# A two-layer vision network on one core: the second scan unrolled, with its decay sums in one batch

## The edit

The loops over the chunks are unrolled on all engines. The three sums of the decays are formed once for all 36 chunks, with one exponential for each kind, ahead of the first turn. The exponentials of a turn are written in place in PSUM, and `s_m` is formed from there. The spread decays `s_r` come from ScalarE, one copy for each head with a scale, and not from GpSimd; there is one buffer of them. The state is held as 48 rows of 384 and not 16 of 768, with zero rows in C and B that choose the half. The gate has three VectorE operations and not four. Loads are issued as their buffers come free, up to four turns ahead. The diff, cut to its core:

```diff
 HH = HEADS // 2
-B_AT, CUM, SUF, TOT, SMALL = P, P + NS, P + NS + HEADS, P + NS + 2 * HEADS, P + NS + 3 * HEADS
+TURNS = NQ * IMAGES
+LOW = 2 * NS
...
-            def load(q, b):
-                at = bass.ds(q * P + b * L, P)
-                sp.wait_ge(x_turned, free(q * 2 + b))
-                sp.wait_ge(yoff, q * 2 + b + CREDIT - 1)
...
+            for t in range(-2, TURNS):
+                if 0 <= t + 1 and t + 3 < TURNS:
+                    sp.wait_ge(yoff, t + 2)
+                    load_c(t + 3)
+                if 0 <= t and t + 2 < TURNS:
+                    sp.wait_ge(gated, t + 1)
+                    load_sz(t + 2)
+                if t + 4 < TURNS:
+                    sp.wait_ge(x_turned, t + 3)
+                    load_x(t + 4)
+                if 0 <= t:
+                    sp.wait_ge(added, t + 1)
+                    store(t)
+                    if t + 2 < TURNS:
+                        load_xin(t + 2)
...
-                a = dab[b][:, HEADS:2 * HEADS]
-                nc.tensor.matmul(psm[:, 0:P], bt[b][:, :], ctr[b][:, :], start=True, stop=True)
-                nc.tensor.transpose(psm[:, B_AT:CUM], bt[b][:, :], ident[0:NS, 0:NS])
-                nc.tensor.matmul(psm[:, CUM:SUF], upto[:, :], a, start=True, stop=True)
-                nc.tensor.matmul(psm[:, SUF:TOT], beyond[:, :], a, start=True, stop=True)
-                nc.tensor.matmul(psm[:, TOT:SMALL], ones[:, :], a, start=True, stop=True).then_inc(sums_ready, 1)
-            def decay(q, b):
-                turn = q * 2 + b
-                pe.wait_ge(r_ready, turn + 1)
-                pe.wait_ge(updated, turn + 1)
+                    nc.tensor.transpose(px[:, j // DC, (j % DC) * P:(j % DC + 1) * P], xc[b][:, j, :], ident[:, :])
+                nc.tensor.transpose(px[:, 0, D:D + NS], bt[b][:, :], ident[0:NS, 0:NS])
+                nc.tensor.matmul(px[:, 1, D:BANK], bt[b][:, :], ca[b][0:NS, :], start=True, stop=True).then_inc(x_turned, 1)
...
+            def sums():
+                pe.wait_ge(prepared, 2)
+                for j, tri in enumerate((upto, beyond, ones)):
+                    ins = nc.tensor.matmul(pd[:, j, 0:NT * HEADS], tri[:, :], da[:, :, HEADS:], start=True, stop=True)
+                ins.then_inc(summed, 1)
...
+            def decay(t):
+                pe.wait_ge(r_ready, t + 1)
+                if t == 0:
+                    pe.wait_ge(es_ready, 3)
+                else:
+                    pe.wait_ge(m_ready, t)
                 for j in range(3):
-                    ins = nc.tensor.matmul(pd[:, j, :], beyond[:, :], r[b][:, 4 * j:4 * j + 4, :], start=True, stop=True)
+                    ins = nc.tensor.matmul(pd[:, j, :], beyond[:, :], r[:, 4 * j:4 * j + 4, :], start=True, stop=True)
                 ins.then_inc(d_ready, 1)
...
+                for half, ct in enumerate((ca, cb)):
+                    ins = nc.tensor.matmul(px[:, half, 0:D], ct[b][:, :], state[b][:, :], start=True, stop=True)
                 ins.then_inc(yoff, 1)
-                pe.wait_ge(m_ready, ready(turn))
-                pe.wait_ge(added, free(turn))
...
-                                           start=True, stop=True)
+                    at = LOW - half * LOW
+                    ins = nc.tensor.matmul(ps[0:ROWS2, 0:D], bz[b][:, at:at + ROWS2], xde[b][:, half * D:(half + 1) * D],
+                                           start=half == 0, stop=half == 1)
                 ins.then_inc(ds_ready, 1)
...
+            for t in range(-2, TURNS):
+                if 0 <= t + 1 < TURNS:
+                    from_state(t + 1)
+                    within(t + 1)
+                    to_state(t + 1)
+                if t + 2 < TURNS:
+                    front(t + 2)
+                if t == -2:
+                    sums()
+                if t == 0:
+                    pe.wait_ge(wo_in, 16)
+                if t >= 0:
+                    turn_y(t)
+                if t + 2 < TURNS:
+                    decay(t + 2)
+                if t >= 0:
...
+                nc.scalar.copy(banks(xs[b][:, :]), px[:, :, 0:D])
+                nc.scalar.copy(bz[b][:, LOW:LOW + NS], px[:, 0, D:D + NS]).then_inc(x_copied, 1)
+            def decay_sums():
+                act.wait_ge(summed, 1)
+                nc.scalar.activation(es[:, :, :, :].rearrange("p a t h -> p a (t h)"), pd[:, 0:2, 0:NT * HEADS], ACT.Exp).then_inc(es_ready, 1)
+                for half in range(2):
+                    rows = slice(half * LOW, half * LOW + LOW)
+                    nc.scalar.activation(et[rows, :, :], pd[rows, 2, 0:NT * HEADS].rearrange("p (t h) -> p t h", h=HEADS)[:, :, half * HH:half * HH + HH],
+                                         ACT.Exp).then_inc(es_ready, 1)
...
+            def spread(t):
+                if t >= 1:
+                    act.wait_ge(d_ready, t)
+                else:
+                    act.wait_ge(prepared, 2)
+                    act.wait_ge(tri_in, 48)
+                tile = tile_of(t)
+                for h in range(HEADS):
+                    ins = nc.scalar.activation(r[:, h, :], upto[:, :], ACT.Copy, scale=da[:, tile, HEADS + h:HEADS + h + 1])
+                ins.then_inc(r_ready, 1)
+            def decays(t):
+                act.wait_ge(d_ready, t + 1)
+                nc.scalar.activation(pd[:, :, :], pd[:, :, :], ACT.Exp).then_inc(ex_ready, 1)
...
-                act.wait_ge(sums_ready, turn + 1)
-                nc.scalar.copy(gs[b][:, :], psm[:, 0:SMALL]).then_inc(gs_ready, 1)
-                act.wait_ge(gs_ready, turn + 2)
-                nc.scalar.activation(es[b][:, :], gs[b][:, CUM:SMALL], ACT.Exp).then_inc(es_ready, 1)
...
-                act.wait_ge(m_ready, turn + CREDIT)
-                nc.scalar.activation(ex[:, :, :].rearrange("p (j h) l -> p j (h l)", j=3), pd[:, :, :], ACT.Exp).then_inc(ex_ready, 1)
...
+            for t in range(-2, TURNS):
+                if t + 2 < TURNS:
+                    turn_x(t + 2)
+                if t == -2:
+                    spread(0)
+                    decay_sums()
+                if t >= 0:
+                    turn_y(t)
+                if 0 <= t + 1 < TURNS:
+                    root(t + 1)
+                if t + 2 < TURNS:
+                    decays(t + 2)
+                if t + 3 < TURNS:
+                    spread(t + 3)
...
-                                            upto[:, :].rearrange("p (a l) -> p a l", a=1).to_broadcast([P, HEADS, P]),
-                                            ALU.mult).then_inc(r_ready, 1)
-                    pool.wait_ge(x_copied, turn + 1)
-                    nc.gpsimd.tensor_tensor(xd1[b][:, :], xs[b][:, :], d1[:, :], ALU.mult).then_inc(xd_ready, 1)
-                    pool.wait_ge(xdt_ready, turn + 1)
...
+            def skip(t):
+                b = t % IMAGES
+                pool.wait_ge(x_copied, t + 1)
+                if t >= IMAGES:
+                    pool.wait_ge(skipped, t - 1)
+                nc.gpsimd.tensor_tensor(xd1[b][:, :], xs[b][:, :], d1[:, :], ALU.mult).then_inc(xd_ready, 1)
+            def decayed_x(t):
+                b = t % IMAGES
+                pool.wait_ge(xdt_ready, t + 1)
+                if t < IMAGES:
+                    pool.wait_ge(es_ready, 3)
+                else:
+                    pool.wait_ge(ds_ready, t - 1)
+                nc.gpsimd.tensor_tensor(by_head(xde[b]), by_head(xdt[b]), heads(es[:, 1, tile_of(t), :]), ALU.mult).then_inc(xde_ready, 1)
...
+                if t >= 1:
+                    dve.wait_ge(m_ready, t)
+                nc.vector.tensor_tensor(gm[:, :], px[:, 1, D:BANK], upto[:, :], ALU.mult).then_inc(gm_ready, 1)
+                dve.wait_ge(gm_ready, t + 1)
+                dve.wait_ge(ex_ready, t + 1)
+                nc.vector.tensor_tensor(m[:, :, :].rearrange("p (j h) l -> p j h l", j=3), pd[:, :, :].rearrange("p j (h l) -> p j h l", l=P),
+                                        gm[:, :].rearrange("p (a b l) -> p a b l", a=1, b=1).to_broadcast([P, 3, 4, P]),
                                         ALU.mult).then_inc(m_ready, 1)
...
-                sv = banks(state[b][:, :])
-                nc.vector.tensor_tensor(sv, sv, pd[0:NS, 0:2, 0:D], ALU.add).then_inc(updated, 1)
-                dve.wait_ge(xd_ready, turn + 1)
-                dve.wait_ge(combined, turn + 1)
-                chain(nc.vector.tensor_tensor(y[b][:, :], y[b][:, :], xd1[b][:, :], ALU.add))
+                nc.vector.tensor_tensor(by_head(state[b], HH), by_head(state[b], HH), heads(et[0:ROWS2, tile, :], ROWS2, HH),
+                                        ALU.mult).then_inc(decayed, 1)
+                dve.wait_ge(combined, t + 1)
+                dve.wait_ge(xd_ready, t + 1)
+                nc.vector.tensor_tensor(y[b][:, :], y[b][:, :], xd1[b][:, :], ALU.add).then_inc(skipped, 1)
+                dve.wait_ge(decayed, t + 1)
+                dve.wait_ge(ds_ready, t + 1)
```

(220 more changed lines are left out.)

147 lines of the change are left out of this document (53 added, 94 removed).

## What the kernel has to compute

```python
A_cumsum = jnp.cumsum(A, axis=-1)
L = jnp.exp(segsum(A))
Y_diag = jnp.einsum('bclhn,bcshn,bhcls,bcshp->bclhp', Cm, Bm, L, X)
decay_states = jnp.exp(A_cumsum[:, :, :, -1:] - A_cumsum)
states = jnp.einsum('bclhn,bhcl,bclhp->bchpn', Bm, decay_states, X)
...
decay_chunk = jnp.exp(segsum(A_last))
new_states = jnp.einsum('bhzc,bchpn->bzhpn', decay_chunk, states)
...
state_decay_out = jnp.exp(A_cumsum)
Y_off = jnp.einsum('bclhn,bchpn,bhcl->bclhp', Cm, states, state_decay_out)
Y = (Y_diag + Y_off).reshape(b, seqlen, h, p)
```

## The kernel as it stood

| what | us |
|---|---|
| time, median of 3 runs | 4668.57 (4665.06 to 4678.71) |
| the profiled execution's own time | 4678.97 |
| its span in the profile | 4677.2 |
| TensorE busy | 3797.6 (81%) |
| VectorE busy | 3277.4 (70%) |
| GpSimd busy | 2053.3 (44%) |
| ScalarE busy | 1843.2 (39%) |
| first instruction of the scan stage | 3753.12 |
| first multiply of the first turn's decays (GpSimd, L2153) | 3770.43 |
| the last two stores of the scan are issued from | 4467.37 |

### One profiled run, no edit

One profiled execution on the slowest core, in us unless ns is written; L12 is line 12 of the kernel. 1 busy time (PEld: TensorE's weight loads), 2 busy tenths in 40 slices (PEclk: granted clock), 3 DMA queues, 4 the chain that ended last, 5 costly groups with the idle time before them and its releaser, 6 DMA issues. The chain is left out here.

```text
span 4677.2 us, 53936 instructions
## 1 busy us (share of the span) xinstructions
PE 3797.6 (81%) x18180; PEld 2252.0 (48%) x18180; DVE 3277.4 (70%) x3830; ACT 1843.2 (39%) x2788; POOL 2053.3 (44%) x1233
## 2 busy tenths in 40 slices
PE   4677867787678767878689999999689868988968
PEld 3333433333333333345467777777445445555522
DVE  6899879987999699947633333333539967777765
ACT  4544454446444644412222222222356612222235
POOL 4299819982899279914500000000546633333300
PEclk9899979998899889988789999999899978888889
DMA  4176726672667056748776666666551222222121
GB/s 151 44 221 220 203 68 223 214 200 91 201 222 210 17 174 222 219 167 287 269 260 230 240 235 232 237 244 221 196 194 71 80 77 65 64 64 62 61 78 61
DMA packets 318303, 770.79 MB, mean 165 GB/s; under 512 B 39394, under 2 KB 168982, under 8 KB 314454
## 3 DMA queue, kind: packets, MB, share of 16 engines
q1 hardware_dynamic: 297094, 688.85, 45.5%
q0 software_dynamic: 16128, 66.07, 4.0%
q10 hardware_dynamic: 4944, 14.22, 0.8%
HBM read 615.45 MB, written 153.58 MB: 164 GB/s over the span
## 5 line engine op out<-in xcount | busy, mean ns | idle before, releaser
L825 POOL TENSOR_TENSOR c_cb<-c_h,c_cb 128x768 f32<-128x768 f32 x576 | 1027.9, 1811 | 32.3 <-DVE c_h L798 25.9
L719 PE MATMUL c_py<-c_cb,ss2d_ident 128*128 128x512 f32 (+1 forms) x2304 | 875.1, 514 | 4.5 <-POOL c_cb L825 4.1
L719 PEld LDWEIGHTS c_py<-c_cb,ss2d_ident 128*128 128x128 f32 x2304 | 424.6, 199 | 392.4 <-issue 336.3
L1673 POOL DMA_INDIRECT g_ye<-yd,l_yat x72 | 77.9, 1082 | 993.0 <-DVE g_eps L1588 972.8
L798 DVE TENSOR_TENSOR_SCAN c_h<-c_a,c_carry,c_pb 128x768 f32<-128x768 f32 x288 | 509.9, 1798 | 0.0
L1387 PE MATMUL m_ph<-m_xt,m_wt 128*128 128x256 f16 x4212 | 482.5, 274 | 4.1 <-DMA m_wt<-wsp 3.6
L740 ACT ACTIVATE c_a<-ss2d_dt,ss2d_aneg 128x768 f32<-128x768 f32 x432 | 402.5, 933 | 192.8 <-DVE c_h L798 170.3
L705 PE MATMUL c_pb<-ss2d_bc,ss2d_sel 96*64 96x512 bf16 (+3 forms) x1152 | 235.3, 356 | 288.9 <-DVE c_h L798 240.4
L1401 PE MATMUL m_py<-m_wt,m_hh 128*128 128x384 f16 x1872 | 462.7, 326 | 0.0
L1435 ACT ACTIVATE m_act_out<-m_ph,m_b 128x256 f32<-128x256 f32 x468 | 196.0, 470 | 656.9 <-PE m_ph L1387 656.9
L1387 PEld LDWEIGHTS m_ph<-m_xt,m_wt 128*128 128x128 f16 x4212 | 409.9, 98 | 57.3 <-issue 3.9
(11 more groups left out here) (321 smaller groups left out, 7143.0 us busy)
## 6 DMA issues: line engine op xcount, KB each, us to landing
m_wt<-wsp SPq DMA_DIRECT2D x78, 2304.0 KB, 8.5
c_cb<-cd SPq DMA_DIRECT2D x384, 384.0 KB, 4.1
c_cb<-cd SPq DMA_DIRECT2D x384, 192.0 KB, 3.8
c_bb<-cd SPq DMA_DIRECT2D x96, 384.0 KB, 5.1
xs<-a_zero SPq DMA_DIRECT2D x75, 384.0 KB, 4.5
c_bb<-cd SPq DMA_DIRECT2D x96, 192.0 KB, 4.4
o_wc<-in_wm POOLq DMA_DIRECT2D x24, 768.0 KB, 10.0
wsp<-o_ws POOLq DMA_DIRECT2D x24, 768.0 KB, 7.5
```

What stands on the lines that cost most here:

```text
L719: ins = nc.tensor.matmul(py[:, top:end], ident[:, :], cb[m % CBUFS][:, top:end], start=False, stop=n == NS - 1)
L825: nc.gpsimd.tensor_tensor(cb[m % CBUFS][:, :], h[m % HBUFS][:, :], cb[m % CBUFS][:, :], ALU.mult).then_inc(weighed, 1)
```

## Forecast, written ahead of the run

TensorE was taken to bound the scan: 15.1 us of work less 0.7 for the sums plus 0.4 for waits gives 14.8 a turn, against 19.2; over 35 turns 154 us saved, giving 4515 us, range 4480 to 4570.

## Measured

The edit saved 3.6% of the run time.

The kernel after the change took 4501.08 us in the median (4499.76 to 4509.1, 4 runs), the kernel before 4673.64 us in the runs beside them (4665.06 to 4679.14). The ratio is 0.9636, with a 95% interval of 0.9615 to 0.9657: 173 us less.

What follows compares the result with a forecast made beforehand.

Steps and rivals of the forecast that it cites:

- TensorE sets the pace: In the scan: TensorE bounds a turn of 19.2 us; its only long idle time is the wait for the chunk's loads.
- its own work in a turn is 15.1 us less the sums: TensorE's work in a quick scan turn: 9.22 + 5.88 = 15.1 us, and 14.4 without the three small sums.
- a turn without idle time becomes the rule: In the scan: loads issued turns ahead make turns like the quick one, with TensorE never idle for long, the rule.
- 1.9 for the wait: TensorE's wait for the chunk's loads before the transposes, 1.9 us a turn, removed by loads issued turns ahead.
- 0.7 for the sums: Three small sums taken out of TensorE's turn: about 0.7 us, estimated from 0.39 for one of three that overlap.
- 0.4 added for waits between the groups: In a scan turn: 0.4 us allowed for waits between the groups, bringing a turn from 14.4 to 14.8 us.
- VectorE's 4.5 us of waiting for the exponentials was slack: In a scan turn: VectorE's 4.5 us wait is slack behind TensorE's chain, not a second bound.
- GpSimd's absence: Beside VectorE's product `s_m`, 2.17 us in the mean: GpSimd's long multiply is gone; no saving was given for it.
- 35 turns of 4.4: Saving over the scan's turns: (19.2 - 14.8) x 35 = 154 us.
- the head and the tail of the stage: Head and tail of the scan stage: claimed to change by few us, with no number given.
- The strongest way to a slower time: Unrolled instruction streams starve engines: 5 us stall a turn, 19.8 us turns, about 4690 us; slower by over 0.3% at 0.04.
- VectorE's work: In a scan turn: VectorE's work, estimated at 12 to 13 us, stays below TensorE's 14.4 us.

## Looking back

### Why the prediction was right, and where it was not

The forecast was 4515 us within 4480 to 4570; the median was 4501.

The main cause of the gain: TensorE, which sets the pace of the scan, lost its idle time and its slow clock. In 300 us of the scan it went from 267 to 300 us busy and from 0.87 to 1.00 of granted clock, and a turn from 19.11 to 14.31 us; 33 such turns are 158 of the 174 us that the stage lost. Of the 4.80 us that a turn lost, 2.1 were idle time (32.7 of 300 us). By an estimate, 2.2 were slow clock: with the old matmuls, no idle time and a granted clock of 1.00 a turn took 14.85 us (seen twice in a row in the kernel before with the loads issued earlier and the decays spread by ScalarE), and 19.11 - 2.1 - 14.85 leaves 2.2. The remaining 0.5 are TensorE's own work.

No single part of the change does this. Put into the kernel before one after another, the parts lower the turn so:

- The loads issued one turn earlier gave 1.85 us a turn (53 us in all).
- The decays spread over the heads by twelve ScalarE copies, and no longer by one GpSimd multiply (128x1536), gave 1.19 us on top (44 us).
- The step from there to the changed kernel with the three small sums still in each turn gave 0.94 us (45 us, some of it in head and tail). It holds the shorter VectorE operations, the exponentials in PSUM, the new layout of the state, the unrolled loop and the loads up to four turns ahead, and they were not run one by one. TensorE has no idle time on either side of this step; what changes is the granted clock, from 0.91 to 1.00.
- The sums out of the turns gave 0.82 us (31 us).

From the other end, the changed kernel with its loads in the old order took 78.6 us more. The loads are the largest part from either end.

Point by point:

- That TensorE sets the pace and that its own work in a turn is 15.1 us less the sums was right. Putting the sums back into the changed kernel cost 30.6 us, with TensorE busy all the time; the sums were put at 0.7 us a turn and measured 0.82.
- That a turn without idle time becomes the rule once the loads come early was the step that failed, though the forecast number did not show it. The sum went from 19.2 to 14.8 us a turn with 1.9 for the wait, 0.7 for the sums and 0.4 added for waits between the groups. That leaves 2.2 us which it dropped without naming a cause. By the estimate above they were nearly all slow clock, and they did not go with the wait: with the loads alone moved one turn earlier the kernel before lost 1.85 us a turn and stopped at 17.26 us and 4620 us. That is 2.4 us above the 14.85 of an undisturbed turn: 0.7 of idle TensorE and, by difference, 1.7 of slow clock (0.91 was granted). It took the other parts of the change to remove them. That these were in the change too, and not the reason given, made this term come out, which is luck.
- That VectorE's 4.5 us of waiting for the exponentials was slack, "not a second bound", belongs to that step and failed too. With only the loads moved, TensorE waited for VectorE instead. VectorE's product and its first gate operation met GpSimd's multiply there (2.71 and 1.52 us in the mean, against 1.76 and 0.67 undisturbed); with the multiply moved to ScalarE the same kernel took 4577 us, 44 us less. TensorE's idle time there was 0.7 us a turn; the other 0.5 of the 1.19 us are not explained by a wait that shows. The prediction counted GpSimd's absence only as comfort. What the shorter VectorE operations gave by themselves was not run.
- The forecast turn was 14.8 us, with 0.4 us for waits between the groups. It measured 14.31: there are no such waits to add. The forecast saved 154 us, 35 turns of 4.4. Measured were 158.5 us in 33 turns of 4.80, and 15.9 us in the head and the tail of the stage, where the forecast had "few".
- With the loads in the old order in the changed kernel the clock fell only to 0.97, and a turn grew by 2.17 us, of which 1.5 were the wait. In the kernel before with early loads and ScalarE's copies it stayed at 0.91, though TensorE shows no idle time in the 300 us. A turn there took 14.85 us where the clock was full and 16.07 in the mean; in between were stretches such as one of 6 us with TensorE busy throughout at a granted 0.57. What holds the clock down in that kernel is open; the sums are not enough for it, since the changed kernel with the sums in each turn kept 1.00.
- The strongest way to a slower time, engines starved by the unrolled instruction streams, did not show: TensorE has no idle time in 300 us of the unrolled scan.
- VectorE's work was put at 12 to 13 us a turn and measured 12.4. ScalarE has room for the twelve copies, as forecast (3.6 us a turn). But in the changed kernel they bring nothing by themselves: with GpSimd's multiply instead, it took 4499.9 us. The exponentials in PSUM already keep the product out of GpSimd's way. With GpSimd's multiply and the exponentials back in SBUF, the time rose to 4518.9 us.

### What to carry to other kernels

When one wait sits in front of the pacing engine, look for the engine that is next behind it before counting that wait as gain: take the wait alone out and see who is waited for then. When a forecast goes from a mean turn to a quick one, name every microsecond of the difference: here the sum let 2.2 us of a turn go without a cause, and removing the wait that was named left a turn 2.4 us too long. The price of two parts that remove the same collision can't be read by undoing one of them; undo both. A queue that issues loads in the order of the program makes a load wait for whatever stands in front of it: here an output sum of an earlier turn, for 1.5 to 1.9 us of each turn.

### What the runs showed of the hardware

- GpSimd's multiply (128x1536, two SBUF inputs) and VectorE hold each other up when VectorE reads two SBUF tensors, the later one for nearly as long as the earlier one still runs: 2.75 became 4.27 us behind a product, and a gate operation of 1.01 became 2.45 behind the multiply. With one operand in PSUM, both kept their lengths (1.76 and 2.75 us) side by side. A gate operation with one SBUF tensor and two scalars for each partition (in the kernel before with early loads) was held up as well, 2.56 us against 0.67.
- One such meeting is left in the changed kernel: VectorE's weighted x (`s_xdt`, two SBUF inputs) takes 2.12 us in the mean beside GpSimd's `s_xd`, and 1.03 us in the run where it starts only as `s_xd` ends (the one with GpSimd's multiply and the exponentials in SBUF). TensorE shows no wait for it.
- TensorE without any idle time in the profile was granted 0.91 of its clock over 300 us in one kernel and 1.00 in another. The first was the kernel before with early loads and ScalarE's copies, the second the changed kernel. In the first the decays' matmuls took 635 ns in the mean, in the second 593. Ends of matmuls are modelled in these records, so short pauses inside a busy stretch may not show.
